# Dense graph attention: the self term moved to VectorE, and the target factors broadcast by DMA

### What is the reference?

```python
def _gat_conv(h, W_l, al, ar, b, src, dst, n):
    hp = h @ W_l
    el = hp @ al
    er = hp @ ar
    e = jax.nn.leaky_relu(el[src] + er[dst], NEG_SLOPE)     # 0.2
    emax = jax.ops.segment_max(e, dst, num_segments=n)
    ex = jnp.exp(e - emax[dst])
    denom = jax.ops.segment_sum(ex, dst, num_segments=n)
    alpha = ex / denom[dst]
    out = jax.ops.segment_sum(hp[src] * alpha[:, None], dst, num_segments=n)
    return out + b
# 100000 edges, and one loop from every node to itself (the self term)
```

### Which lines change?

`attend_dense` gets a DRAM tensor `per_tile`. At the start of a band TensorE transposes B and DD (52 rows of 128 values), ScalarE copies them out of PSUM and sends them to `per_tile`. For every group but the first, GpSimd then reads the group's 2 x 256 values back with a partition step of 0, so that each partition gets all of them, into one of two buffers `across`. It may do so when the last weigh of two groups back and lift 0 of the group before are done. Lifts and joins of these groups read `across` in SBUF in place of PSUM; group 0 still uses diagonals and ones. Self products and their diagonals are gone: VectorE adds `self_w` to the denominators, forms `own_mix` and adds `own_mix` times the own rows to the output, by one more scalar_tensor_tensor per tile.

```diff
@@ gpsimd
+                bands = bands_of(pool)
+                with pool.Fori(0, bands) as b:
+                    when(pool, c, rows_kept, b * 16 + 16)
+                    with pool.Fori(1, NG) as g:
+                        n = b * NG + g
+                        when(pool, c, weighed, n * Q + Q)
+                        when(pool, c, lifted, n * Q - (Q - 1))
+                        pool.dma_start(across[:, bass.ds(n % 2, 1), :, :].rearrange("p o k w -> p (o k) w"),
+                                       bass.AP(per_tile.tensor, g * W, [[0, P], [COLS * P, 2], [1, W]])).then_inc(across_in, 16)
@@ scalar
+                def keep_rows(b):
+                    when(act, c, rows_turned, b + 1)
+                    when(act, c, rows_kept, b * 16)
+                    act.activation(tall[:, :], ps[0:2 * COLS, 5, 0:P], ACT.Copy).then_inc(rows_out, 1)
+                    when(act, c, rows_out, b + 1)
+                    act.dma_start(per_tile.rearrange("(r p) -> r p", p=P), tall[:, :]).then_inc(rows_kept, 16)
...
-                def lift(b, g, q):
+                def lift(b, g, q, first):
                     n = b * NG + g
-                    if q == 0:
-                        when(act, c, spread, n + 2)
+                    if q == 0 and first:
+                        when(act, c, spread, b + 1)
+                    if q == 0 and not first:
+                        when(act, c, across_in, (b * (NG - 1) + g) * 16)
                     when(act, c, joined, n * Q + (q + 1))
                     for h in range(QH):
                         at = q * QH + h
-                        ins = act.activation(low_at(n * Q + q, h), spread_of(n, W, 2 * W), ACT.Copy, scale=factors[:, C, at:at + 1])
+                        ins = act.activation(low_at(n * Q + q, h), spread_of(n, 1, first), ACT.Copy, scale=factors[:, C, at:at + 1])
...
-                    if not last:
-                        diagonals(b, g + 1)
...
-                    own_diagonals(b, g, LAST if last else G)
...
                         if k == 0:
                             when(act, c, raised, b * 2 + 1)
-                            diagonals(b, 0)
-                    when(act, c, selfed, b + 1)
+                            diagonals(b)
+                            keep_rows(b)
@@ tensor
+                def spreads(b):
+                    when(pe, c, raised, b * 2 + 1)
+                    pe.transpose(ps[0:2 * COLS, 5, 0:P], factors[:, B:DD + 1, :].rearrange("p k t -> p (k t)"), c.ident[:, :]).then_inc(rows_turned, 1)
+                    when(pe, c, diagonal, b + 1)
+                    pe.matmul(spread_now, c.ones[:, :], diag[:, :, :].rearrange("p k n -> p (k n)"), start=True, stop=True)
+                    pe.matmul(spread_too, c.ones[:, :], diag[:, 0:G, :].rearrange("p k n -> p (k n)"), start=True, stop=True).then_inc(spread, 1)
...
-                    if not last:
-                        spreads(b, g + 1)
...
-                    own_products(b, g, size)
@@ vector, join
-                        ins = dve.scalar_tensor_tensor(w[:, at, :], spread_too(n), factors[:, A, at:at + 1], low_at(n * Q + q, h), ALU.mult, ALU.max)
+                        ins = dve.scalar_tensor_tensor(w[:, at, :], spread_too if first else spread_of(n, 0, False), factors[:, A, at:at + 1], low_at(n * Q + q, h), ALU.mult, ALU.max)
@@ vector, compare
-                    when(dve, c, summed, n + 2)
-                    ch(dve.tensor_scalar(has_, dens_of(n, size), 0.0, 0.5, ALU.is_gt, ALU.subtract))
+                    when(dve, c, multiplied, n * Q + 2 * Q)
+                    ch(dve.tensor_tensor(all_den[:, 0:size], dens_of(n, size), self_w[:, mine], ALU.add))
+                    ch(dve.tensor_scalar(has_, all_den[:, 0:size], 0.0, 0.5, ALU.is_gt, ALU.subtract))
@@ vector, factor
-                    ch(dve.tensor_tensor(mix[:, 1, 0:size], dens_of(n, size), fade[:, 1, 0:size], ALU.mult))
+                    ch(dve.tensor_tensor(mix[:, 1, 0:size], all_den[:, 0:size], fade[:, 1, 0:size], ALU.mult))
...
                     dve.sem_inc(factored, 1)
+                    ch.add(dve.tensor_tensor(own_mix[:, 0:size], self_w[:, mine], mix[:, 1, 0:size], ALU.mult))
@@ vector, blend
                         ch.add(dve.scalar_tensor_tensor(out_of(g, k), sums_of(b * NG + g, k, D), mix[:, 1, k:k + 1], out_of(g, k), ALU.mult, ALU.add))
                     ch.join()
+                    for k in range(size):
+                        mine = own_rows[:, bass.ds((g * G + k) * RW + 1, D)]
+                        ch.add(dve.scalar_tensor_tensor(out_of(g, k), mine, own_mix[:, k:k + 1], out_of(g, k), ALU.mult, ALU.add))
+                    ch.join()
                     dve.sem_inc(finished, 1)
```

More of the change, by code:

```diff
@@ L1473, in _, with attend_dense @@
                     dve.sem_inc(told, 1)
-def attend_dense(nc, c, name, counts, rows, own_rows, out, clear):
+def attend_dense(nc, c, name, counts, rows, own_rows, out, clear, per_tile):
     RW = D + 2
@@ L1491, in attend_dense @@
         w, low = sb("w", [P, HI, W]), sb("low", [P, 2, QH * W])
-        diag, self_d = sb("diag", [P, 2 * G, P]), sb("self_d", [P, G, P])
+        diag = sb("diag", [P, 2 * G, P])
+        tall, across = sb("tall", [2 * COLS, P]), sb("across", [P, 2, 2, W])
+        rows_turned, rows_out, rows_kept, across_in = (sem(n) for n in ("rows_turned", "rows_out", "rows_kept", "across_in"))
+        own_mix, all_den = sb("own_mix", [P, G]), sb("all_den", [P, G])
         far, own_far, inside, own_inside, under = (sb(n, [P, COLS]) for n in ("far", "own_far", "inside", "own_inside", "under"))
@@ L1505, in attend_dense @@
         ended, ended_t, ended_d, el_in = sem("ended"), sem("ended_t"), sem("ended_d"), sem("el_in")
-        apart, raised, selfed, cut, emptied = (sem(n) for n in ("apart", "raised", "selfed", "cut", "emptied"))
-        diagonal, spread, selves, lifted, joined = (sem(n) for n in ("diagonal", "spread", "selves", "lifted", "joined"))
-        weighed, multiplied, summed = (sem(n) for n in ("weighed", "multiplied", "summed"))
+        apart, raised, cut, emptied = (sem(n) for n in ("apart", "raised", "cut", "emptied"))
+        diagonal, spread, lifted, joined = (sem(n) for n in ("diagonal", "spread", "lifted", "joined"))
+        weighed, multiplied = (sem(n) for n in ("weighed", "multiplied"))
         lowered, scaled, factored, faded, finished = (sem(n) for n in ("lowered", "scaled", "factored", "faded", "finished"))
@@ L1518, in attend_dense @@
         held_of = lambda n, q: held[:, half(n), q * QH:(q + 1) * QH, :].rearrange("p o h d -> p (o h d)")
-        spread_of = lambda n, a, b: ps[:, bass.ds(4 + n % 2, 1), a:b].rearrange("p o n -> p (o n)")
-        spread_too = lambda n: ps[:, bass.ds(6 + n % 2, 1), 0:W].rearrange("p o n -> p (o n)")
+        spread_now, spread_too = ps[:, 4, :], ps[:, 6, 0:W]
+        spread_of = lambda n, which, first: (spread_now[:, which * W:(which + 1) * W] if first else
+                                             across[:, bass.ds(n % 2, 1), which, :].rearrange("p o n -> p (o n)"))
         sums_of = lambda n, k, size: ps[:, bass.ds((n % 2) * G + k, 1), 0:size].rearrange("p o n -> p (o n)")
@@ L1560, in _, with diagonals @@
                 bands = bands_of(act)
-                def diagonals(b, g):
-                    n = b * NG + g
[L1565 to L1577, removed]
-                def lift(b, g, q):
-                    n = b * NG + g
-                    if q == 0:
-                        when(act, c, spread, n + 2)
+                def diagonals(b):
+                    for k in range(G):
+                        act.activation(diag[:, k, :], c.ident[:, :], ACT.Copy, scale=factors[:, B, k:k + 1])
+                    for k in range(G):
+                        ins = act.activation(diag[:, G + k, :], c.ident[:, :], ACT.Copy, scale=factors[:, DD, k:k + 1])
+                    ins.then_inc(diagonal, 1)
+                def keep_rows(b):
[5 more added lines that the diff above has]
+                def lift(b, g, q, first):
+                    n = b * NG + g
+                    if q == 0 and first:
+                        when(act, c, spread, b + 1)
+                    if q == 0 and not first:
+                        when(act, c, across_in, (b * (NG - 1) + g) * 16)
                     when(act, c, joined, n * Q + (q + 1))
@@ L1592, in lift @@
                             at = q * QH + h
-                            ins = act.activation(w[:, at, :], spread_of(n, 0, W), ACT.Copy, scale=factors[:, A, at:at + 1])
+                            ins = act.activation(w[:, at, :], spread_of(n, 0, first), ACT.Copy, scale=factors[:, A, at:at + 1])
                     ins.then_inc(lifted, 1)
@@ L1606, in group @@
                 def group(b, g, first=False, last=False):
-                    lift(b, g, 0)
-                    lift(b, g, 1)
-                    lift(b, g, 2)
-                    if not last:
-                        diagonals(b, g + 1)
-                    lift(b, g, 3)
```

(30 more changed lines are left out.)

### What did one profiled run look like?

One profiled execution on the slowest core, in us unless ns is written; L12 is line 12 of the kernel. 1 busy time (PEld: TensorE's weight loads), 2 busy tenths in 40 slices (PEclk: granted clock), 3 DMA queues, 4 the chain that ended last, 5 costly groups with the idle time before them and its releaser, 6 DMA issues. The chain is left out here.

```text
span 5093.0 us, 66295 instructions
## 1 busy us (share of the span) xinstructions
PE 2852.5 (56%) x15435; PEld 2105.8 (41%) x15474; DVE 3178.7 (62%) x7737; ACT 1614.7 (32%) x2880; POOL 2031.4 (40%) x1967
## 2 busy tenths in 40 slices
PE   0540065698798695376853399949500133344447
PEld 0430055587687585355641144447400022222224
DVE  8886687676577656233427644452556777777774
ACT  0233043576576121143421344422201222222222
POOL 1136411100100152677761000016377777777761
PEclk9999999899899697588976699969755566766679
DMA  0412344542542323011115644432343333333220
GB/s 33 77 20 44 17 185 178 175 139 72 180 134 78 116 65 108 10 32 33 40 32 174 215 165 154 169 111 68 98 117 92 91 90 87 93 93 84 76 63 20
DMA packets 341254, 487.22 MB, mean 96 GB/s; under 512 B 171623, under 2 KB 259055, under 8 KB 339058
## 3 DMA queue, kind: packets, MB, share of 16 engines
q1 hardware_dynamic: 207778, 269.98, 16.9%
q0 software_dynamic: 86064, 176.05, 13.0%
q10 hardware_dynamic: 47264, 39.68, 2.5%
HBM read 369.96 MB, written 137.24 MB: 100 GB/s over the span
## 5 line engine op out<-in xcount | busy, mean ns | idle before, releaser
L2329 POOL DMA_INDIRECT l3a_got<-rows,l3a_idx x896 | 943.7, 1053 | 311.6 <-issue 272.9
L2423 PE MATMUL ps<-l3a_xt,l3a_w 128*128 128x512 f32 (+1 forms) x448 | 269.0, 764 | 630.6 <-ACT l3a_h L2367 630.6
L1662 PE MATMUL ps<-l0a_all_rows,l0a_w 128*128 128x257 f32 x2500 | 557.7, 382 | 28.3 <-DVE l0a_w L1782 28.3
L1662 PEld LDWEIGHTS ps<-l0a_all_rows,l0a_w 128*128 128x128 f32 x2500 | 476.6, 191 | 102.2 <-issue 32.0
L2054 PE MATMUL ps<-l2a_table,l2a_count 128*128 128x512 bf16 x1837 | 412.0, 385 | 70.9 <-ACT l2a_count L1999 64.8
L2730 POOL DMA_INDIRECT l1a_got<-rows,l1a_idx x384 | 383.6, 999 | 131.2 <-issue 128.4
L2423 PEld LDWEIGHTS ps<-l3a_xt,l3a_w 128*128 128x128 f32 x448 | 113.2, 278 | 765.3 <-issue 765.0
L2353 ACT ACT_TABLE_LOAD x99 | 127.0, 1283 | 773.8 <-DVEq L2493 773.8
L2054 PEld LDWEIGHTS ps<-l2a_table,l2a_count 128*128 128x128 bf16 x1875 | 185.4, 99 | 297.8 <-issue 82.9
L2753 PE MATMUL ps<-xt,l1w_w 128*128 x640 | 207.4, 483 | 150.8 <-ACT l1a_h L2807 105.7
L1587 ACT ACTIVATE l0a_low<-ps,l0a_factors x650 | 254.6, 510 | 86.6 <-PE ps L1652 79.1
(11 more groups left out here) (995 smaller groups left out, 6635.4 us busy)
## 6 DMA issues: line engine op xcount, KB each, us to landing
l0a_held<-counts SPq DMA_DIRECT2D x130, 640.0 KB, 3.9
counts<-count_held SPq DMA_DIRECT2D x13, 3200.0 KB, 9.8
l2a_held<-counts SPq DMA_DIRECT2D x65, 640.0 KB, 3.9
l3a_got<-rows,l3a_idx POOLq DMA_INDIRECT x896
l_y<-l1a_y_sb ACTq DMA_DIRECT2D x20, 640.0 KB
l2a_table<-rows SPq DMA_DIRECT2D x16, 640.0 KB, 4.8
l2a_state<-l2a_seen SPq DMA_DIRECT2D x1, 9984.0 KB
l2a_seen<-l2a_state POOLq DMA_DIRECT2D x12, 768.0 KB, 5.9
```

The lines of the kernel that those rows point to most:

```text
L1662: ins = pe.matmul(sums_of(n, k, D + 1), w[:, at, k * P:(k + 1) * P], all_rows[:, at, 1:RW], start=(at == 0), stop=False)
L2329: pool.indirect_dma_start(out=got[:, at:at + RW], out_offset=None, in_=rows[:, :], in_offset=bass.IndirectOffsetOnAxis(ap=idx[:, a, k:k + ...
L2423: ins = pe.matmul(ps[:, m, 0:size * P], w1[:, x, k, m * P:(m + 1) * P], xt[:, 0:size, k, :], start=(k == 0), stop=(k == KT - 1))
```

### How long did it take before?

| what | value |
|---|---|
| median of 3 runs | 5090.71 us (5090.44 to 5094.86) |
| profiled execution, span | 5093.0 us |
| TensorE busy | 2852.5 us, 56% |
| VectorE busy | 3178.7 us, 62% |
| ScalarE busy | 1614.7 us, 32% |
| GpSimd busy | 2031.4 us, 40% |
| attend_dense, layer 0 | 922 to 1258 us of the span |
| attend_dense, layer 1 | 1310 to 1643 us of the span |

### Did it help?

The edit saved 0.59% of the run time.

The changed kernel takes 5062.36 us (median of 4 runs, 5057.74 to 5066.14) against 5090.57 (4 runs) for the kernel before: a ratio of 0.9941 on record, with a 95% interval from 0.9928 to 0.9954 (the two medians divided give 0.9945). Run again beside the experiments it came to 0.9936 (0.9922 to 0.9950). The prediction was 5069 us with a range from 5045 to 5084. The profiled span fell from 5093.0 to 5064.4 us.

What follows compares the result with a forecast made beforehand. It took TensorE, busy throughout each 23.87 us group, as the bound. A 22.9 us ring would save 10.9 us per layer, 22 for both: span 5093.0 to 5071, less 2.3 from profile to median, 5069 us; range 5045 to 5084.

Steps and rivals of the forecast that it cites:

- a ring of VectorE and ScalarE: VectorE's written order over one group, including its waits for ScalarE's lifts, would set the pace instead of TensorE's 21.7 us.
- The ring at 22.9: VectorE's cycle per group after the change, summed term by term: 22.9 us, bounds 22.1 and 23.4; chance 0.68.
- join 0 to join 2: Loop through ScalarE's lift 2 in VectorE's cycle: 6.20 us with slower lifts, from 5.80, bounds 5.8 and 6.4.
- the rest: Join 2, `weigh` 1 and the step into the next `compare`: 2.92 us, from 3.84 with a 0.95 wait.
- The wait before join 2: VectorE waiting for ScalarE's `w` from lift 2, about 1.4 us per group after the change.
- Three readings on the way: VectorE waits at three places; TensorE's last chunk waits for a group's last `weigh`; TensorE starts waiting after three groups.
- SBUF as the source: Lifts and joins reading SBUF instead of PSUM: joins at no cost, each lift 0.04 us more.
- The 0.40 for an activation: One ScalarE lift from SBUF takes 0.40 us, against 0.36 from PSUM; bounds 0.36 and 0.475.
- The rival that halves this rate: scalar_tensor_tensor from two SBUF tensors at half rate, 0.26 us more each; ring 24.7, kernel slower at 5109 us; chance 0.08.
- The start of the layer: Extra transpose, copy, wait and DMA issue before the second Exp, about 1 us, hidden: cost 0, bounds 0 and 0.5.
- The sum: Gain per layer: eleven periods from 23.87 to 22.9 us give 10.7, group 0 +2.15, last group and tail -1.9; net 10.9.
- The tail: Last group and tail, running behind VectorE: its additions less the self product's 0.43 cost 1.9 us per layer together.

Runs made afterwards that it cites:

- either cut in the ring: The changed kernel with ScalarE writing five w before five low in lift 2 (0.9902), or without blend's two self additions (0.9894); ratios to the kernel before.
- the same cut in the kernel before: The kernel before with ScalarE writing its five w before its five low in lift 2; 5093.21 against 5090.95 us, ratio 1.0004.
- self term alone: The kernel before with only the self term moved to VectorE, target factors still spread by TensorE; 5072.66 against 5093.12 us, ratio 0.9961.

### Why was the prediction right?

**The bound moves from TensorE to a ring of VectorE and ScalarE.** Right, and shown from three sides: TensorE waits for `weigh` in the profile after, either cut in the ring brings TensorE back at 21.70, and the same cut in the kernel before does nothing.

**The ring at 22.9.** Measured 22.53 and 22.67. Term by term in layer 1, forecast in brackets: `compare` to join 3 1.99 (2.08), join 3 1.99 (1.97), `weigh` 1.40 (1.40), `factor` 1.53 (1.60), join 4 1.41 (1.42), `weigh` 1.40 (1.40), `blend` 2.46 (2.49), last `weigh` 1.41 (1.42), join 0 to join 2 6.13 (6.20), the rest 2.81 (2.92). Five of the ten terms were too long by more than 0.01, and only join 3 was too short, by 0.02: 0.37 in all. The largest were those in which I had rounded up small things: `all_den` takes 0.19, not 0.25, and the rest was charged 0.08 that lies under the `weigh` and 0.03 by a slip (3.84 - 0.95 is 2.89, not 2.92). The wait before join 2 is 1.26, forecast 1.4. In layer 0 the ring is 0.14 longer; join 4 has an idle time of 0.26 us there that the profile puts to issue. The second profile of the changed kernel has the same difference between the layers; what makes it stays open.

Three readings on the way were wrong and did not reach the sum. VectorE waits for ScalarE's `w` before join 2 as well, 0.25 us, so at four places and not three. TensorE does not wait for the last `weigh` of a group, but above all for `weigh` 2. And the first idle time that the profile sets down to it comes in the fifth group of layer 0 (after 440 records) and the sixth of layer 1 (after 540), not after three: it falls behind by 0.8 to 1.0 us per group and not by 1.2.

**SBUF as the source.** The 0.40 for an activation was right, the upper bound of 0.475 far off. The joins cost the same from either memory:

```profile
L1774 DVE SCALAR_TENSOR_TENSOR l0a_w<-l0a_across,l0a_factors,l0a_low x240: 472/478/488, 960.0 to 1593.6; 128x256 f32 x120
...
L1774 DVE SCALAR_TENSOR_TENSOR l0a_w<-ps,l0a_factors,l0a_low x20: 473/476/484, 944.1 to 1322.6; 128x256 f32<-128x256 f32 x20
```

(Shortest, median and longest in ns.) 478 ns with both tensors in SBUF and 476 with one in PSUM. The rival that halves this rate falls. The Trainium skill (Vector Engine (DVE) Microarchitecture Reference, Points that are easy to get wrong) has half the rate for two SBUF sources that are not bf16, and gives as its reason that no read port is left for reading back the accumulator. The joins ask for no accumulator; for them the measurement decides against the half rate.

**The start of the layer.** Hidden, as forecast: ScalarE still waits 2.15 us for the spread before its first lift in layer 0. The first product even comes 0.7 us earlier after the stage's start (26.4 us in place of 27.1 in layer 0, 21.9 in place of 22.7 in layer 1).

**The sum.** Forecast 10.9 us per layer, measured 13.6 and 17.4. Of the excess, 11 x (22.9 - 22.67) = 2.5 and 11 x (22.9 - 22.53) = 4.1 are the ring. The tail cost 2.05 in layer 0 and 1.4 in layer 1 (forecast 1.9). The stretch up to the first `compare` gave 2.5 in layer 0 (forecast 2.15) and 4.1 in layer 1. So the step that was mis-sized is the ring, by 0.2 to 0.4 us of 22.9; over 22 groups that is 6.6 us, the size of the 7 us between 5069 and 5062. That it fits so closely is luck: start and tail gave another 2.6 us over the forecast, and the rest of the program gave back 2.4.

### What carries over to other kernels?

When work is taken off the engine that sets the pace, write out the next engine's whole cycle, with the waits that other engines put into it, before you count the gain: here 2.15 us came off TensorE and 1.2 to 1.3 arrived. Two parts of a change that each help alone need not add, so measure each by itself; the part that loads the next bound may be worth nothing. And look at the order in which a helper engine writes two results when only one of them waits for a buffer: putting the free one first cost no memory and gave two thirds as much again (0.9902 against 0.9941).

### What did the runs show of the hardware that I had not expected?

TensorE's granted clock rose earlier in layer 1 after the change. These are windows of 3 us from near the first products, before and after (the last numbers are the clock, the DMA share and GB/s):

```profile
1333.00:1336.00 3.00, 2.81 (x7) 2.26 (x8) 2.89 (x2) 3.00 (x11) 0.00 (x0) 0.50 1.03 425
1336.00:1339.00 3.00, 3.00 (x9) 2.36 (x8) 2.83 (x6) 3.00 (x10) 0.00 (x0) 0.50 1.01 418
1339.00:1342.00 3.00, 3.00 (x15) 2.57 (x14) 2.91 (x3) 0.99 (x4) 0.00 (x0) 0.94 1.03 428
```

```profile
1318.00:1321.00 3.00, 2.82 (x7) 2.27 (x8) 2.77 (x2) 2.79 (x8) 0.00 (x0) 0.50 1.02 425
1321.00:1324.00 3.00, 3.00 (x14) 2.55 (x13) 3.00 (x7) 3.00 (x10) 0.00 (x0) 0.87 1.01 422
```

Both started at 0.50 (1.2 GHz) behind an idle stretch of some 10 us. Before, the clock stayed there for 6.1 us from the first product on, after for 3.6. The products of group 0 took 1.2 us less by it, part of the 4.1 in layer 1. It is no effect of the change that one can rely on: in layer 0 it was the other way round (4.6 us before, 5.2 after), and over both layers of all nine profiles the stay lies between 2.8 us (self term alone, layer 0) and 6.1, behind the same 10 us of idling. The work in these microseconds is nearly the same, so I take it for a matter of where the stage falls in time; no run tested that.
